# The expert stages in 39 slots in place of 40, and the wait of the copy to ys on the ring that it writes

## The edit

SLOT_TILES becomes 39. The turns stay five, and the last has 7 steps; tables by turn are padded to 40 entries. Each ring's semaphore now has its own count from the stage before (10, 10, 10 and 9 slots). The copy of slot t-1 to ys[(t-1) % 4] waited for the landings of ring t % 4; it now waits for those of ring (t-1) % 4, the buffer that it writes.

```diff
@@ -34,9 +34,10 @@
 
-SLOT_TILES = TILES * TOPK + EXPERTS
+SLOT_TILES = TILES * TOPK + EXPERTS - 1
 RING = 4
 TURN = 2 * RING
+TURNS = -(-SLOT_TILES // TURN)
 SMALL_LOADS = 4
@@ -53,8 +54,8 @@
 CONST, CONST_COLS = columns(dict(ident=P, ones=P, head=HEADS, group=GROUPS))
-MOE_CONST, MOE_COLS = columns(dict(rank=EXPERTS, full=TILES, upto=EXPERTS * EXPERTS, tile_no=SLOT_TILES, row_no=P,
-                                   part_no=1, digit=SLOT_TILES, pair_no=TOPK * TILES, pad_row=SLOT_TILES))
+MOE_CONST, MOE_COLS = columns(dict(rank=EXPERTS, full=TILES, upto=EXPERTS * EXPERTS, tile_no=TURNS * TURN, row_no=P,
+                                   part_no=1, digit=TURNS * TURN, pair_no=TOPK * TILES, pad_row=SLOT_TILES))
 
@@ -846,13 +847,14 @@
         gates = sb("gates", [P, TOPK, TILES], F32)
-        turn_experts = sb("turn_experts", [P, SLOT_TILES // TURN], I32)
+        turn_experts = sb("turn_experts", [P, TURNS], I32)
         src_row = sb("src_row", [P, SLOT_TILES], U32)
...
         in_landed, out_landed, got, first_added, weighed, second_added = rings
-        BEFORE = 16 * layer * (SLOT_TILES // RING)
+        PER_RING = [len(range(j, SLOT_TILES, RING)) for j in range(RING)]
+        BEFORE = [16 * layer * n for n in PER_RING]
         shape = [P, TILES, EXPERTS]
@@ -902,12 +904,12 @@
             token = rb("token", [P, SLOT_TILES], F32)
-            past = rb("past", [P, SLOT_TILES, EXPERTS], F32)
-            tile_expert = rb("tile_expert", [P, 1 + SLOT_TILES], F32)
-            digits = rb("digits", [P, SLOT_TILES // TURN, TURN], F32)
-            word = rb("word", [P, SLOT_TILES // TURN], F32)
-            word_i = rb("word_i", [P, SLOT_TILES // TURN], I32)
-            top_digit_i = rb("top_digit_i", [P, SLOT_TILES // TURN], I32)
+            past = rb("past", [P, TURNS * TURN, EXPERTS], F32)
+            tile_expert = rb("tile_expert", [P, 1 + TURNS * TURN], F32)
+            digits = rb("digits", [P, TURNS, TURN], F32)
+            word = rb("word", [P, TURNS], F32)
+            word_i = rb("word_i", [P, TURNS], I32)
+            top_digit_i = rb("top_digit_i", [P, TURNS], I32)
             ps_t = [rctx.enter_context(nc.psum_tensor(f"m{layer}_ps_t{i}", [P, 512], F32)) for i in range(2)]
@@ -990,7 +992,7 @@
                     dve.tensor_tensor(tile_is[:, :, :], tile_of[:, :].unsqueeze(2).to_broadcast([P, PAIRS, SLOT_TILES]),
-                                      table("tile_no").unsqueeze(1).to_broadcast([P, PAIRS, SLOT_TILES]), ALU.is_equal
+                                      table("tile_no")[:, 0:SLOT_TILES].unsqueeze(1).to_broadcast([P, PAIRS, SLOT_TILES]), ALU.is_equal
                                       ).then_inc(tiles_known, 1)
@@ -998,8 +1000,8 @@
 
-                    then(dve.tensor_tensor(past[:, :, :], table("tile_no").unsqueeze(2).to_broadcast([P, SLOT_TILES, EXPERTS]),
-                                           end_tile[:, :].unsqueeze(1).to_broadcast([P, SLOT_TILES, EXPERTS]), ALU.is_ge))
+                    then(dve.tensor_tensor(past[:, :, :], table("tile_no").unsqueeze(2).to_broadcast([P, TURNS * TURN, EXPERTS]),
+                                           end_tile[:, :].unsqueeze(1).to_broadcast([P, TURNS * TURN, EXPERTS]), ALU.is_ge))
                     dve.memset(tile_expert[:, 0:1], 0.0)
@@ -1009,7 +1011,7 @@
                     then(dve.tensor_copy(word_i[:, :], word[:, :]))
-                    then(dve.tensor_scalar(top_digit_i[:, :], tile_expert[:, 0:SLOT_TILES:TURN], float(EXPERTS ** TURN),
+                    then(dve.tensor_scalar(top_digit_i[:, :], tile_expert[:, 0:TURNS * TURN:TURN], float(EXPERTS ** TURN),
                                            None, ALU.mult))
@@ -1134,7 +1136,7 @@
                 sem("hid_ready"), sem("ht_done"), sem("front_kept"), sem("back_kept"), sem("y_done"), sem("y_kept"))
-            TURNS = SLOT_TILES // TURN
+            LAST = (SLOT_TILES - 1) % TURN
 
@@ -1144,7 +1146,7 @@
                         step(turn, j)
-                for j in range(TURN):
+                for j in range(LAST + 1):
                     step(TURNS - 1, j)
@@ -1165,7 +1167,7 @@
 
-                        pe.wait_ge(in_landed[j % RING], BEFORE + 16 * rounds(turn, j) + 16)
+                        pe.wait_ge(in_landed[j % RING], BEFORE[j % RING] + 16 * rounds(turn, j) + 16)
                         pe.transpose(ps_x[:, 0:P], xs[j % RING][:, :], ident).then_inc(t_done, 1)
@@ -1208,8 +1210,8 @@
                     turns(step, pe.Fori)
-                    back(SLOT_TILES - 1, 1)
-                    down(SLOT_TILES - 1, 1, expert[TURN - 1])
+                    back(SLOT_TILES - 1, LAST % 2)
+                    down(SLOT_TILES - 1, LAST % 2, expert[LAST])
 
@@ -1232,7 +1234,7 @@
                     turns(step, act.Fori)
-                    front(SLOT_TILES - 1, 1)
+                    front(SLOT_TILES - 1, LAST % 2)
 
@@ -1255,9 +1257,10 @@
                         dve.wait_ge(y_done, t + 1)
-                        if not (isinstance(turn, int) and rounds(turn, j) == 0):
-
-                            dve.wait_ge(out_landed[j % RING], BEFORE + 16 * rounds(turn, j))
+                        used = rounds(turn, j - 1) if j else turn * (TURN // RING) - 1
+                        if not (isinstance(used, int) and used == 0):
+                            ring = (j - 1) % RING
+                            dve.wait_ge(out_landed[ring], BEFORE[ring] + 16 * used)
                         dve.tensor_copy(ys[(j - 1) % RING][:, :], ps_y[:, 0:P]).then_inc(y_kept, 1)
@@ -1275,8 +1278,8 @@
                     turns(step, dve.Fori)
-                    rest(SLOT_TILES - 1, 1)
-                    keep(TURNS, 0, SLOT_TILES - 1)
+                    rest(SLOT_TILES - 1, LAST % 2)
+                    keep(TURNS - 1, LAST + 1, SLOT_TILES - 1)
                     for t in range(TILES):
@@ -1316,7 +1319,7 @@
                     for j in range(RING):
-                        sp.wait_ge(out_landed[j], BEFORE + 16 * (SLOT_TILES // RING))
+                        sp.wait_ge(out_landed[j], BEFORE[j] + 16 * PER_RING[j])
                     for q in range(TILES // 4):
@@ -1407,9 +1410,9 @@
     put(m, MOE_CONST, "upto", (e[None, :] <= e[:, None]).astype(np.float32).reshape(1, -1))
-    put(m, MOE_CONST, "tile_no", np.arange(SLOT_TILES))
+    put(m, MOE_CONST, "tile_no", np.arange(TURNS * TURN))
     put(m, MOE_CONST, "row_no", i)
-    put(m, MOE_CONST, "digit", np.tile(EXPERTS ** np.arange(TURN), SLOT_TILES // TURN))
+    put(m, MOE_CONST, "digit", np.tile(EXPERTS ** np.arange(TURN), TURNS))
     put(m, MOE_CONST, "part_no", i[:, None])
```

## The computation

```python
def _L0_ffn_ref(x, router_w, router_b, gate_w, up_w, down_w):
    logits = jnp.einsum('bth,eh->bte', x, router_w) + router_b
    topv, topi = jax.lax.top_k(logits, TOP_K)              # TOP_K = 2 of 8 experts
    gates = jax.nn.softmax(topv, axis=-1)
    def body(acc, inputs):
        e, gw, uw, dw = inputs
        w = jnp.sum(gates * (topi == e), axis=-1)
        h = jax.nn.silu(jnp.einsum('bth,fh->btf', x, gw)) * jnp.einsum('bth,fh->btf', x, uw)
        y = jnp.einsum('btf,hf->bth', h, dw)
        return (acc + y * w[..., None], None)
...
x = x + _L0_attn_a_ref(_layernorm(x, axis=-1), ...)
x = x + _L0_ffn_ref(_layernorm(x, axis=-1), ...)
x = x + _L0_attn_b_ref(_layernorm(x, axis=-1), ...)
x = x + _L0_ffn_ref(_layernorm(x, axis=-1), ...)
```

## The kernel as it stood

| | |
|---|---|
| median of 3 runs | 839.55 us (839.2 to 839.75) |
| the profiled execution | 839.7 us, its span 837.9 us |
| mean granted clock of TensorE | 0.895 |
| TensorE matmul busy | 693.5 us (83% of the span) |
| VectorE busy | 507.8 us (61%) |
| ScalarE busy | 369.5 us (44%) |
| GpSimd busy | 340.9 us (41%) |
| scatters of ys | 80, the first at 278.0 us, the last at 821.0 us |
| from the issue of a scatter to its landing | 2.3 us median, 4.0 us at most |
| load of y, last stage | issued at 823.33 us |

### Its profile

How to read it: one execution, slowest core, us unless ns; L and a number is a source line. 1 busy time by engine, 2 the same in 40 slices (tenths; PEclk the granted TensorE clock), 3 DMA queues, 4 the chain that set the end, 5 groups by cost and what they waited for, 6 DMA issues and landing times. The chain is left out here.

```text
span 837.9 us, 16869 instructions
## 1 busy us (share of the span) xinstructions
PE 693.5 (83%) x5072; PEld 565.4 (67%) x5073; DVE 507.8 (61%) x1383; ACT 369.5 (44%) x841; POOL 340.9 (41%) x492
## 2 busy tenths in 40 slices
PE   1888899998674999997189999999998626999991
PEld 1666666665374888886178887888785525888881
DVE  3767777787276555553676766676671383555554
ACT  5276666666531333332325554555454202333332
POOL 1565545647024566662002222222223025666640
PEclk9689999999875999999579999999999657999996
DMA  8500000000010111121300000000000201111115
GB/s 317 193 1 2 2 0 0 0 0 1 5 56 13 43 45 43 44 43 41 84 1 2 4 2 2 0 1 1 1 1 2 60 0 35 45 44 45 44 32 161
DMA packets 24192, 29.59 MB, mean 35 GB/s; under 512 B 4177, under 2 KB 20178, under 8 KB 23634
## 3 DMA queue, kind: packets, MB, share of 16 engines
q1 hardware_dynamic: 19026, 18.51, 6.8%
q0 software_dynamic: 5120, 10.50, 4.7%
HBM read 20.47 MB, written 8.39 MB: 34 GB/s over the span
## 5 line engine op out<-in xcount | busy, mean ns | idle before, releaser
L379 POOL TENSOR_SCALAR_AFFINE_SELECT cw_probs<-cw_probs 128x256 f32<-128x256 f32 x128 | 52.1, 409 | 154.6 <-ACT cw_probs L421 154.1
L1311 POOL DMA_INDIRECT y_dram<-m_ys,m_dst_row x80 | 78.7, 984 | 69.4 <-DVE m_ys L1261 69.4
L1222 ACT COPY m_hid_t<-m_ps 128x256 f32<-128x256 f32 x80 | 29.8, 372 | 156.3 <-PE m_ps L1181 156.3
L859 POOL DMA_INDIRECT m_xs<-xn_dram,m_src_row x80 | 77.5, 968 | 45.9 <-issue 20.7
L361 POOL TENSOR_TENSOR a_k_st<-a_k_all,consts 96x256 fp32r<-96x256 f32 x128 | 73.7, 610 | 44.9 <-DVE a_k_all L512 44.9
L524 DVE TENSOR_REDUCE a_row_max<-a_ps_s 128x2 f32<-128x512 f32 x128 | 83.6, 684 | 11.8 <-PE a_ps_s L631 11.6
L1189 PEld LDWEIGHTS m_ps<-down_w,m_hid_t 128*128 128x128 f32 x640 | 82.8, 191 | 11.0 <-issue 4.8
L425 ACT ACTIVATE a_probs<-a_ps_st 128x512 f32<-128x512 f32 x128 | 73.9, 598 | 32.2 <-PE a_ps_st L667 31.4
L1189 PE MATMUL m_ps<-down_w,m_hid_t 128*128 x640 | 85.2, 276 | 1.4 <-DVE m_hid_t L1253 1.3
L421 ACT ACTIVATE cw_probs<-c_ps_st 128x512 f32<-128x512 f32 (+1 forms) x128 | 62.6, 492 | 52.4 <-PE c_ps_st L582 49.3
L1253 DVE COPY m_hid_t<-m_ps 128x256 f32<-128x256 f32 x80 | 34.0, 425 | 57.1 <-PE m_ps L1181 57.1
(11 more groups left out here) (235 smaller groups left out, 1841.4 us busy)
## 6 DMA issues: line engine op xcount, KB each, us to landing
m_y<-y_dram SPq DMA_DIRECT2D x16, 256.0 KB, 4.9
gate_lo<-in_gate_w SPq DMA_DIRECT2D x1, 2048.0 KB, 9.2
up_lo<-in_up_w SPq DMA_DIRECT2D x1, 2048.0 KB, 14.3
down_w<-in_down_w SPq DMA_DIRECT2D x1, 2048.0 KB, 18.8
xn_dram<-m_xn SPq DMA_DIRECT2D x8, 256.0 KB, 2.4
m_xs<-xn_dram,m_src_row POOLq DMA_INDIRECT x80, 2.5
y_dram<-m_ys,m_dst_row POOLq DMA_INDIRECT x80, 2.3
cw_probs<-in_c_wqT SPq DMA_DIRECT2D x1, 1024.0 KB
```

The lines of the kernel that those rows point to most:

```text
L379: pool.affine_select(out=diag, in_=diag, compare_op=ALU.is_ge, fill=0.0, base=0, pattern=[[0, 2], [1, P]], channel_multiplier=-1).then_inc ...
L859: pool.indirect_dma_start(out=xs[t % RING][:, :], out_offset=None, in_=xn_dram[:, :], in_offset=bass.IndirectOffsetOnAxis(ap=src_row[:, t: ...
L1311: pool.indirect_dma_start(out=y_dram[:, :], out_offset=bass.IndirectOffsetOnAxis(ap=dst_row[:, t - 2:t - 1], axis=0), in_=ys[(t - 2) % RIN ...
```

## On the chip

Run time went down by 0.94%.

| | before | after |
|---|---|---|
| median of 6 runs each | 840.44 us (839.2 to 842.2) | 832.86 us (831.39 to 834.12) |
| ratio after / before | | 0.9906, 95% interval 0.9891 to 0.9921 |
| the profiled execution, its span | 839.7 us, 837.9 us | 833.15 us, 831.4 us |
| mean granted clock of TensorE | 0.895 | 0.889 |
| TensorE matmul busy | 693.5 us | 689.9 us |

The kernel became faster by 0.8 to 1.1%, and the median lies inside the range. The two profiled executions differ by 6.5 us of span.

The account below looks back on a forecast made before the run. TensorE was taken to set the pace where the change acts. One slot pitch per stage, 2.93 + 2.79 us, rounded up to 5.8 us off 839.55, gave 833.7 us, with 8 chances in 10 between 832.0 and 835.6.

Parts of the forecast that it names:

- What a removed slot gives: At the end of each expert stage: one slot pitch off, 2.93 us in the second and 2.79 us in the first.
- That all of it lies on the path to the end: Behind each stage's last slot: the next stage and final sums wait for the last scatter; what follows only moves earlier.
- That the moved wait brings nothing: At the copies to ys: no gain, as they show no idle time before them, so none waited for a landing.
- thresholds which differ by ring cost nothing that matters: In the loop on VectorE: perhaps some more register instructions, against 0.70 us of slack in each slot.
- The clock as the way to the other side: Behind the first stage, TensorE at 0.50 for 14 us longer: 7 us lost, about 841 us; chance of slower 0.03.

## Looking back

### Why the prediction was right

**The cause.** Each expert stage computed one slot (128 rows that belong to one expert) fewer, and TensorE, which sets the pace there (97 of 100 us busy at a granted clock of 1.00 before and after), was free that much sooner. From its first to its last scatter the first stage took 112.52 us where it took 115.29, and the second 112.28 where it took 115.56: together 6.05 us. With 39 slots and the old wait the kernel took 835.26 us beside 840.76 us for the kernel before, a ratio of 0.9936 (0.9922 to 0.995). With 43 slots it took 859.69 us, which is 18.9 us more. The slots are the main cause, and it is shown from both sides.

**What a removed slot gives** was put at one pitch (the time from one slot to the next) in each stage: 2.93 us in the second and 2.79 us in the first, rounded up to 5.8 us in all. The stages gave 6.05 us in the profiled pair. The mechanism holds, and the sum is 4% small. The first stage gave 2.77 us (2.85 in a second execution of the changed kernel and 2.89 in one with the old wait, against the same execution of the kernel before), which is the pitch that was put. The second gave 3.28 us (3.37 and 3.20 in the others), about 0.35 us more than the 2.93 that were put. Why the second stage gave more than one pitch stays open.

**That all of it lies on the path to the end** held. Behind the last slot nothing waited for anything older: the stretch between the stages became no longer (312.14 to 311.34 us), and that behind the last scatter grew from 16.91 to 17.41 us. A second execution of the changed kernel had 17.00 us there, and one with 40 slots and the new wait 17.82 us, so the 0.50 us cannot be put down to the slots.

**That the moved wait brings nothing** held. With 40 slots and only the wait moved the kernel took 841.38 us beside 840.76, a ratio of 1.0006 (0.9995 to 1.0016). The reading it rested on was too wide: four copies to ys were looked at, and none had idle time before it. Of all 80 copies of the kernel before, 8 had, but all 8 waited for TensorE and none for a landing (what was waited for, us in total, times):

```profile
PE m_ps L1189: 4.7, 8
```

The old wait, for the scatter of slot t-4 when slot t-1 is copied, came three pitches (about 8.8 us) behind the copy that feeds that scatter. The scatter is issued about 0.6 us behind its copy, and its data landed after 2.3 us in the median and 4.0 us at most, so the old wait had about 4 us to spare and the new one gets a pitch more. A wait that is met before the engine comes to it costs nothing, and so it can be moved to a still older scatter for nothing. The other half of this step, that thresholds which differ by ring cost nothing that matters, held too: in the second stage, where they differ, the changed kernel took 2.955 us a slot on the mean, against 2.963 before.

**The clock as the way to the other side** did not come about. The prediction named as its main risk that TensorE, which resumes at a granted clock of 0.50 behind the first stage, would be held there for 14 us longer. In the 47 us behind the last scatter of the first stage the mean granted clock was 0.63 before and 0.62 after (the windows, first before and then after):

```profile
393.00:440.00 47.00, 21.99 (x114) 18.96 (x115) 30.28 (x109) 12.04 (x28) 3.32 (x9) 0.63 0.18 47
```

```profile
390.00:437.00 47.00, 22.74 (x118) 19.72 (x119) 30.23 (x109) 12.49 (x29) 3.31 (x9) 0.62 0.16 47
```

Over the whole stretch between the stages it was 0.86 in both. A transfer at the head of the causal attention, which follows that stage, was issued 46.01 us behind the last scatter before (439.30 less 393.29) and 45.18 us behind it after (435.55 less 390.37).

These are the two transfers, from the timeline of the DMA queue, first before and then after:

```profile
439.30 0.62 SPq L334 DMA_DIRECT2D c_t_hi<-c_neg_max  x1
```

```profile
435.55 0.63 SPq L335 DMA_DIRECT2D c_t_hi<-c_neg_max  x1
```

**What is beyond the sum.** The forecast of 833.7 us was 5.8 us off 839.55, the median of three runs of the kernel before. The changed kernel took 832.86 us, and six runs of the kernel before had a median of 840.44. So the time was met within 0.9 us, while the gain was 1.8 us larger than forecast: in part the nearness is luck. The same kernel measured once more took 835.92 us, above the end of the range at 835.6.

The first measurement showed 7.58 us between the medians, which is 1.5 us more than the slots gave. Measured again beside the kernel before on another occasion the same kernel was 4.84 us faster, 1.2 us less than the slots gave; the two ratios are 0.9906 (0.9891 to 0.9921) and 0.993 (0.991 to 0.9951). Two executions of the changed kernel differed by 3.2 us of span, and their expert stages by 0.2 us. So the excess needs no cause in the change. That the head of the attention behind the first stage gains some tenths of a microsecond from the change cannot be excluded by these runs: from the last scatter to the transfer above it took 46.01 us before and 46.07 with 40 slots and the new wait, but 45.18, 45.57 and 44.55 in the three kept executions with 39 slots, and 45.50 with 43.

The Trainium skill, page "TensorE: Matmul & The Clock Gate", section "What's actually happening", says that how many matmuls run at the lower clock at a kernel's start varies between runs of the same kernel. The traces show a like difference further on in the kernel: the two executions of the changed kernel had a mean granted clock of 0.889 and 0.887. From 200 to 220 us they were granted 1.00 and 0.91, and in the steady part of the stages 1.00 in both. The windows of that stretch, in the first execution and then in the second:

```profile
200.00:220.00 20.00, 16.62 (x144) 9.46 (x143) 8.63 (x17) 13.84 (x30) 9.35 (x9) 1.00 0.00 1
```

```profile
200.00:220.00 20.00, 17.60 (x145) 10.98 (x147) 10.12 (x20) 13.59 (x29) 10.64 (x12) 0.91 0.01 2
```

In the stretch up to the first scatter TensorE was busy for 218.36 us in the first execution and 220.64 us in the second, for the same 1,616 matmuls, and between the stages for 252.67 and 254.25 us, for the same 2,000. That is 3.86 us more, at a mean granted clock of 0.85 in place of 0.86 in both stretches, where the two stretches together were 3.78 us longer. So the lower clock is the likely source of the 3.2 us of span. It was not isolated by an experiment.

### What to carry to other kernels

When one engine is full and its work comes in equal pieces one behind another, a piece removed is worth about one pitch of the pieces, read between the same instruction of neighbouring pieces (here 2.77 and 3.28 us for pitches of 2.79 and 2.93), and the drain behind the last one only moves. Before a wait is moved, compare when its event lands with when the engine comes to it: here it had about 4 us to spare, and moving it showed no price and no gain. For a gain of under 1%, time the kernel again on another occasion and split the span at fixed instructions, since the part that the change doesn't touch can differ by half of the gain: here by 3.4 us where the slots gave 6.05.

### What the runs showed of the hardware

The slots run as turns of 8, and the boundary between two turns costs about 1.1 us. Inside the loop the intervals between copies to ys of the kernel with 43 slots are 2.8 to 3.0 us, and one per turn is 4.0 to 4.1 us. In the changed kernel TensorE stands idle at such a boundary while the profile shows nothing that it waits for ("issue"), by the timeline of TensorE's weight loads and matmuls:

```profile
317.43 1.05 PE L1191 MATMUL m_ps<-down_w,m_hid_t 128*128 x8
...
319.08 0.19 PEld L1174 LDWEIGHTS m_ps<-gate_hi,m_xs_hi 128*128 128x128 f32 x1 [0.79 <-issue]
319.09 0.49 PE L1174 MATMUL m_ps<-gate_hi,m_xs_hi 128*128 x1 [0.61 <-issue]
...
321.26 0.97 PEld L1191 LDWEIGHTS m_ps<-down_w,m_hid_t 128*128 128x128 f32 x8 [0.41 <-issue]
```

By the program, the sequencer branches there and reads the word with the experts of the next 8 slots into a register. The trace shows 0.79 us of idle weight loads at the boundary, and 0.41 us more ahead of the down product of the same step. It does not split them between the branch and the read. The first stage of the changed kernel has four boundaries, with intervals of 3.78, 4.05, 3.97 and 3.53 us in place of 2.88, which is 3.8 us together.

The executions of one kernel lie further apart than its stages do: the changed kernel took 831.39 to 837.04 us in 12 runs, while in the two kept executions, from its first to its last scatter a stage took the same time within 0.1 us (112.52 and 112.44, 112.28 and 112.19).
